# Transposes of the next tile issued ahead of a tile's matmuls, in the second feed-forward matmul on eight cores

### What is the reference?

```python
def qlinear(x, w, b):
    xq, sx = act_quant(x)      # per row, integers from -128 to 127
    wq, sw = weight_quant(w)   # -1, 0, 1
    y = jnp.einsum('bsd,hd->bsh', xq, wq) / (sx * sw)
    return y + b
...
h = qlinear(h, w1, b1)
h = jax.nn.gelu(h, approximate=False)
out = qlinear(h, w2, b2)
...
x = x + _layernorm(_L0_ffn_ref(_layernorm(x, axis=-1), ...), axis=-1)
```

### What does the change do?

The loop body is split in two functions: `emit_tr` (the transposes of a tile and their copies) and `emit_mm` (its matmuls, the scaling, the norm, the residual and the store). Before, tile tt was transposed, then multiplied. Now the transposes and copies of tile 0 come first, and each turn of the loop emits those of tile tt+1 and then the matmuls and the rest of tile tt. The loads are emitted one tile earlier. No instruction is added or left out.

```diff
-            emit_ld(0)
-            for tt in range(NT):
+            def emit_tr(tt):
                 p = tt % 2
-                if tt + 1 < NT:
-                    emit_ld(tt + 1)
                 evm[tt] = [me.cnt["v"] + b + 1 for b in range(4)]
...
                         assert me.mark(iv, "v") == evm[tt][b]
+
+            def emit_mm(tt):
+                nonlocal psO_rel
+                p = tt % 2
 
                 @blk.tensor
                 def _(t):
...
                 self.postln_residual(ha[:, 0:1024], tt, src="xres", dst=dstname)
                 psO_rel = [("v", epidone)]
+
+            emit_ld(0)
+            emit_ld(1)
+            emit_tr(0)
+            for tt in range(NT):
+                if tt + 2 < NT:
+                    emit_ld(tt + 2)
+                if tt + 1 < NT:
+                    emit_tr(tt + 1)
+                emit_mm(tt)
             self.barrier()
```

### What does the profiler show before the change?

The page is one execution under the profiler, slowest core; times in us unless marked ns, Lnnn a source line. Parts: engine busy times, 40 slices in busy tenths (PEclk is TensorE's granted clock), DMA queues, the critical chain, the costliest instruction groups (busy, mean ns, idle before and its releaser), DMA issues.

```text
span 10859.3 us, 84746 instructions; the slowest of 8 cores (10835.0 to 10859.3 us)
## 1 busy us (share of the span) xinstructions
PE 4951.5 (46%) x23758; PEld 2283.0 (21%) x24204; DVE 4527.4 (42%) x9926; ACT 3118.9 (29%) x3876; POOL 1.0 (0%) x7
## 2 busy tenths in 40 slices
PE   3444665133333346652333444444544344553666
PEld 1112332111111123321111111222221122222333
DVE  2222333444444442222334555555555544444222
ACT  1111223334444421111223333333333344442111
POOL 0000000000000000000000000000000000000000
PEclk9878887566666668776666666666666577776777
DMA  2111011400110132221000000000000311114211
GB/s 74 41 37 58 30 36 54 148 29 29 35 35 29 52 142 75 78 76 47 29 18 20 16 12 12 8 12 8 8 8 8 124 45 47 47 48 159 78 70 70
DMA packets 159400, 530.37 MB, mean 49 GB/s; under 512 B 49316, under 2 KB 65764, under 8 KB 137447
## 3 DMA queue, kind: packets, MB, share of 16 engines
q1 hardware_dynamic: 158952, 524.93, 14.1%
HBM read 373.88 MB, written 150.99 MB: 48 GB/s over the span
## 4 chain that ended last, share of the span: by engine, by line
PE 39%; DVE 24%; ACT 17%; issue 9%; DVEq 4%; DMA 4%; ACTq 3%; SPq 0%; another core or an unknown queue 0%; POOL 0%; POOLq 0%
PE psO L1604 9%; PE psS L1396 9%; PE psT L182 5%; DVE negmh L497 4%; ACT pp L525 4%; PE psS L462 3%; PE psO L1104 3%; PE psO L827 3%; PE psS L655 2%; ACTq L1331 2%; DVE pp L585 2%; DMA wtmp<-w 2%; ACT hbuf L1464 2%; DVE ppT L1122 2%; ACT L391 2%
## 5 line engine op out<-in xcount | busy, mean ns | idle before, releaser
L1604 PE MATMUL psO<-wq2T,hqT 128*128 128x512 bf16 x3980 | 1009.5, 416 | 81.7 <-DVE hqT L1589 73.1
L1396 PE MATMUL psS<-wq1T,xqT 128*128 128x512 bf16 x4004 | 1010.4, 415 | 26.3 <-DVE ha L1412 11.3
L391 ACT ACT_TABLE_LOAD x128 | 164.2, 1283 | 2890.6 <-DVE st L374 2890.6
L182 PE MATMUL psT<-identb,pp 128*128 128x128 bf16 x4752 | 542.8, 251 | 875.9 <-DVE pp L585 825.7
L497 DVE TENSOR_REDUCE negmh<-psS 128x1 f32<-128x1024 f32 (+5 forms) x720 | 729.2, 1035 | 392.5 <-PE psS L462 363.0
L462 PE MATMUL psS<-kl,qTb 128*128 128x512 bf16 (+3 forms) x1132 | 485.7, 523 | 805.1 <-ACT pp L525 787.3
L525 ACT ACTIVATE pp<-psS,negmh 128x1024 bf16<-128x1024 f32 (+5 forms) x720 | 693.1, 964 | 493.7 <-DVE negmh L497 490.4
L182 PE MATMUL psT<-identb,xq 128*128 128x128 bf16 x512 | 64.8, 307 | 1473.8 <-DVE xq L1317 1473.8
L182 PEld LDWEIGHTS psT<-identb,pp 128*128 128x128 bf16 x4752 | 379.1, 112 | 1048.1 <-issue 923.0
L1122 DVE COPY ppT<-psT 128x512 bf16<-128x512 bf16 x1056 | 443.7, 424 | 342.6 <-PE psT L182 319.4
L1604 PEld LDWEIGHTS psO<-wq2T,hqT 128*128 128x128 bf16 x4096 | 426.7, 105 | 649.5 <-issue 280.9
(11 more groups left out here) (163 smaller groups left out, 7292.8 us busy)
## 6 DMA issues: line engine op xcount, KB each, us to landing
wtmp<-w SPq DMA_DIRECT2D x128, 512.0 KB, 4.2
h_q<-hq SPq DMA_DIRECT2D x64, 1024.0 KB, 4.8
wtmp<-w SPq DMA_DIRECT2D x32, 2048.0 KB, 8.3
hqs<-h_q SPq DMA_DIRECT2D x64, 1024.0 KB, 5.7
xres<-xst SPq DMA_DIRECT2D x96, 512.0 KB, 2.8
xa<-xres SPq DMA_DIRECT2D x96, 512.0 KB, 5.6
xst<-xres SPq DMA_DIRECT2D x96, 512.0 KB, 3.2
xa<-x SPq DMA_DIRECT2D x32, 512.0 KB, 3.6
```

Source lines behind the costliest of these rows:

```text
L182: return te.matmul(out_ap, in_ap, self.identb[:], is_transpose=True, start=start, stop=stop, skip_group_check=True)
L391: s.activation(out=me.lnt[:], in_=me.st2[:, 1:2], func=AF.Ln, bias=me.epsv[:], scale=1.0)
L1396: last = t.matmul(me.psS[:, hf * 512:hf * 512 + 512], B["xqTp"][:, dc * 128:dc * 128 + 128], wq1T[:, dc * HID + k * 512:dc * HID + k * 512 ...
L1604: last = t.matmul(me.psO[:, e * 512:e * 512 + 512], hqT[:, p * 4096 + hc * 128:p * 4096 + hc * 128 + 128], wq2T[:, hc * 1024 + e * 512:hc ...
```

### How fast was the old version?

| | before |
|---|---|
| median of 3 runs | 10854.09 us (10852.27 to 10858.03) |
| profiled execution: time / span of its slowest core | 10860.82 us / 10859.3 us |
| spans of the eight cores | 10835.0 to 10859.3 us |
| busy PE / DVE / ACT | 46% / 42% / 29% |
| matmuls of the changed stage (PE, L1604) | 1009.5 us busy, 416 ns mean |
| copies of the transposes (DVE, L1589) | 256, median 690 ns |
| transposes of the changed stage (PE, L182 from hqs) | 189.5 us busy, 513.6 us idle before them behind DVE L1589 |
| DVE idle before L1619 | 1059.5 us, of it 1027.7 behind PE L1604 |

### Did it help?

Change in run time: -1.0%.

With the transposes emitted ahead, the kernel takes 10743.82 us (median of 8 runs, 10726.40 to 10772.27), against 10856.06 us (8 runs, 10847.16 to 10866.61) for the kernel before: ratio 0.9899, 95% interval 0.9885 to 0.9913. The change is 1.0% faster, 112 us. The forecast had the sign, but only 66 us of it, and the time lies under the range.

A forecast was written before the change was run, and what follows sets the result against it. It took the TensorE-VectorE hand-over in each feed-forward layer's second half to set the pace, not DMA. Gains of 51 us (tile gaps) and 20 (last tiles) less 5 (first tiles) gave 66 us less: 10,788 us, range 10,765 to 10,812.

The forecast's parts named there:

- That the copies and transposes would still stand behind the norm of the tile before: Second feed-forward half: VectorE still evicts tile tt+2 only behind tile tt's norm; TensorE still stands in the third transpose group.
- The wait behind the transposes, 1.05 us a tile: Between a tile's last transposes and its matmuls: the wait for the last evictions, 1.05 us a tile, falls away.
- That the clock would give back a part of it, so 0.85 us a tile: Matmuls starting at low clock: gain between 0.6 and 1.05 us, taken as 0.85 for 30 gaps per layer, 51 us.
- The lower of its two values, 0.6 us: Tile matmuls: if the clock rises when it did before, starting 1.05 us earlier brings 2.3 matmuls, or 0.6 us.
- The last tile, 10.1 us a layer: Last tile: no transposes left ahead, matmuls need only the scaling and start 10.1 us earlier; 20 us in two layers.
- The first tile, 2.7 us lost a layer: Ahead of the first tile: four more transpose groups, 0.93 us each, replace the 1.05 us wait; 5 us lost in two layers.
- The slower case, the clock rising ten matmuls later in each tile: Each tile's matmuls: later clock costs 1.9 us against 1.05 gained, time about 10,890 us; chance of slower 0.02.

### Why was the prediction right in sign and too small?

The measured outcome, 112 us less with 126.9 us less in the two stages, has this main cause: the pause of TensorE between the last transposes of a tile and its first matmul is gone. It was worth 104 us in two layers, as putting it back alone showed (stages of 867.2 and 868.9 us in place of 815.7 and 816.7). About 75 of them are its length, 1.25 us in 60 gaps; the other 29 are the clock. The 64 matmuls of a tile, its burst, take 13.97 us when they run wholly at 2.4 GHz; they start at 1.2 GHz, and with the pause the clock rises later in them. Of the 29 us, 27 are in the tiles with the pause and 1.7 in the last burst of layer 1. The remaining 23 us are the last tile of each layer.

- *That the copies and transposes would still stand behind the norm of the tile before.* Right. TensorE waits 499 us for the copies in the third group of transposes (513.6 before), and 8.26 us in each tile. Emitting a tile ahead hid nothing of the norm; it hid the last copies.
- *The wait behind the transposes, 1.05 us a tile.* Found in the right place, sized 0.2 us too small. The start-to-start distance from the third group of transposes to the matmuls fell from 2.91 to 1.66 us, 1.25 less. The prediction took the printed end of the transposes as the time from which the wait counts, and that end is modelled. This is 12 us of the error in 60 tiles.
- *That the clock would give back a part of it, so 0.85 us a tile.* This is the step that failed, by its sign. The prediction let the clock rise at the same moment as before or with the matmuls, in which case an earlier start gains at most its own length. Measured, the bursts became 0.41 us shorter, in the mean from 15.74 to 15.33 us: the tile gained 1.25 + 0.41 = 1.66 us, twice the 0.85. In 60 tiles that is 100 us in place of 51. (The lower of its two values, 0.6 us, also took 0.26 us for each matmul saved, a mean over a burst that ran in part at the low level; half of 1.05 us is 0.52.) With the pause in place the shortest in tiles 1 to 30 took 15.25 us (on the cores whose matmul records are complete), which is 2.5 us at 1.2 GHz; without it bursts of 14.46 us appear, 1.0 us at 1.2 GHz. What TensorE does right ahead of the matmuls matters: with transposes up to the first matmul the clock can rise sooner in the burst than with 1.05 us of idle time between them.
- *Whether it was the place of the pause, or only more idle time.* With nearly the same idle time in each tile but ahead of the transposes (12.02 us from the end of one burst to the start of the next) the bursts took 15.24 us and the stages 849 us; with it between transposes and matmuls (12.08 us) 15.77 us and 867 to 869 us. How these 18 to 20 us a layer divide between the place and the 0.06 us is not shown, as the kernel with the pause lies at an edge: 15.25 us is the shortest burst it reaches, and a cycle that stays the same would need 15.23. That the place counts is shown: with still more idle time ahead of the transposes (12.49 us) the bursts settled at 14.81 us, which none with the pause reached.
- *The last tile, 10.1 us a layer.* Right for the wait, and too small for the whole: the gap ahead of its burst fell from 12.07 to 1.96 and 2.28 us, and in the changed kernel the clock had not fallen after so short a stop, so that the burst took 13.97 us on every core in place of 15.67 and 16.07. The clock does not always stay up: with the pause put back the last burst of layer 1 took 15.66 us on six of eight cores after the same short stop, its first 3.3 us at 1.2 GHz. With the last tile held back beside the pause, the stages took 12.5 and 10.5 us more (879.7 and 879.4 us against 867.2 and 868.9).
- *The first tile, 2.7 us lost a layer.* Nearly right: 2.2 and 2.3 us measured.
- *The slower case, the clock rising ten matmuls later in each tile.* It did not come: in the mean the clock rose 0.8 us earlier in the burst (twice the 0.41).

The rise does not follow TensorE's restart at a fixed distance. When a useless VectorE instruction of 0.69 us in one layer and of 1.75 us in the other stood ahead of the transposes, both layers had a cycle of 27.31 us, with bursts of 15.88 and 14.81 us. And with the pause put back the bursts after a late one went 16.93, 16.09, 15.66, 15.45, 15.34, 15.28 (core 1): what they have over 15.25 halves each time. Both follow if the rises keep 27.3 us apart by themselves: a burst that starts 1 us sooner then spends 1 us more at the low level, ends only 0.5 us sooner, and so halves its deviation. In the first two bursts of that row the rises come out 27.3 us apart, though the bursts start 29.0 us apart. The Trainium skill says in "TensorE: Matmul & The Clock Gate", Part 1, "What's actually happening", that what the gate goes by is free-running and does not reset when a kernel starts. The trace agrees: the rises keep their own distance and don't follow the start of the burst.

The same page of the Trainium skill says in its Part 4, "PE-mode transpose", that transpose-mode work does not count as TensorE being busy in the same way. Here the measurement decides, and it shows that transposes right ahead of the matmuls are not the same as 1.05 us of idle time there: bursts go down to 14.46 us with them, and not under 15.25 us with the idle time. Whether they count in full no run here shows.

What stays open is small: 10 us between the 122 us that the stages and the first tile account for and the 112 us of the medians. It fits the stretches at a granted clock of 0.81 that single cores show in unchanged stages (core 1 of the changed kernel was 42.8 us late by them before the first changed stage), but no run isolates it.

### What carries over to other kernels?

Where an engine's order is load, transpose, copy, matmul, moving the next tile's transposes ahead hides only what stands behind them: ask which wait is still in the chain (here the norm, 8.3 us a tile, stayed), and count the gap from start to start rather than from a modelled end. A short pause of TensorE right ahead of a burst that starts at the low clock can cost more than its length, here 1.66 us for 1.25; 1.2 us of idle time added ahead of the transposes cost 1.1 us. These prices hold for this cycle: another length of the gap can give another price. Time the last turn of a loop apart: with nothing left to transpose it gained over 11 us by itself, more than six other tiles together.

### What did the runs show that had not been expected?

A tile's cycle can lock. Added idle times of 0.61, 1.20 and 1.67 us (gaps of 11.43, 12.02 and 12.49 us against 10.82) all gave a cycle of about 27.3 us and stages of 848 to 851 us, 33 to 34 us over the changed kernel: where the clock falls in each tile and rises again on its own moments, a small saving or loss in the idle time can show as nothing, and the next as a full microsecond a tile.
